# Group statistics in smaller parts, answers laid out by partition and added by TensorE, and a linear context folded into the output weights

### What does this kernel compute?

```python
x = x + conv3x3(_gn(x), f1)                   # group norm over 32 groups of 4 channels
x = x + attention(_gn(x), ...)                # second group norm, on the sum of before
t = tokens(x)
# linear attention, on ln(t)
k = softmax(k, axis=-1)                       # over the tokens of an image
q = softmax(q, axis=-2)                       # over the 16 channels of a head
context = einsum('bhdn,bhen->bhde', k, v)
out = einsum('bhde,bhdn->bhen', context, q)
t = t + einsum('bcl,dc->bld', out, Wout) + bout
t = t + experts_top1(ln(t))                   # 8 experts
t = t + causal_attention(ln(t))
t = t + experts_top2(ln(t))                   # 16 experts: weight0 * answer0 + weight1 * answer1
return images(t)
```

### What does the change do?

The group statistics of images 4 to 15 become two parts, images 4 to 7 before the first scores and images 8 to 15 two at a time in slots 0 to 3 with their group means in slots 5 to 7; the group mean of images 0 to 3 moves between the two row sums of TensorE. An answer row's place in memory goes by partition first. In the last step TensorE adds the second answer through a second product with the identity in place of VectorE's addition, and every second pair is copied out by VectorE. The linear stage multiplies the masked context by the output weights and scales the product by the inverse key sums, instead of scaling the context and projecting afterwards.

```diff
-                        (keep.mean2, keep.rstd2, slice(CHUNK, IMAGES))]
+                        (keep.mean2, keep.rstd2, slice(CHUNK, 2 * CHUNK)),
+                        (keep.mean2, keep.rstd2, slice(2 * CHUNK, IMAGES))]
...
                     filtered.group_means(pe, 0)
-                    filtered.sum_rows(pe)
+                    filtered.sum_rows(pe, 0)
                     filtered.group_means(pe, 1)
+                    filtered.sum_rows(pe, 1)
...
                 for g in slots:
-                    if first and g == rest.start:
-                        filtered.group_means(pe, 2)
+                    if first and g == -8:
+                        filtered.mean_of_groups(pe, 2)
+                    if first and g == -6:
+                        filtered.variance_of_groups(pe, 2)
+                    if first and g == 0:
                         pe.wait_ge(filtered.rows_copied, len(ROWS_BY_PE))
-                        pe.wait_ge(filtered.var_copied, 3)
+                    if first and g == 5:
+                        filtered.mean_of_groups(pe, 3)
+                    if first and g == 7:
+                        filtered.variance_of_groups(pe, 3)
+                    if first and g == 8:
+                        pe.wait_ge(filtered.var_copied, 4)
...
-                    if first and g == rest.start:
-                        filtered.group_stats(dve, 2)
+                    if first and g == -10:
+                        filtered.image_stats(dve, 2, range(CHUNK, 2 * CHUNK))
+                    if first and g == -7:
+                        filtered.group_spread(dve, 2)
+                    if first and g == -5:
+                        filtered.group_variance(dve, 2)
...
+                    if first and 0 <= g < CHUNK:
+                        filtered.image_stats(dve, 3, range(2 * (g + CHUNK), 2 * (g + CHUNK) + 2))
+                    if first and g == 5:
+                        filtered.group_spread(dve, 3)
+                    if first and g == 7:
+                        filtered.group_variance(dve, 3)
...
                 def finish_context(q):
-                    dve.wait_ge(k_inverted, q + 1)
-                    if q > 0:
-                        dve.wait_ge(o_made, q)
+                    if q > 0:
+                        dve.wait_ge(out_folded, q)
                     dve.wait_ge(context_made, q + 1)
-                    for p in range(2):
-                        last = nc.vector.scalar_tensor_tensor(context[:, p, :], tile(bank_o, p), k_rsum[:, p:p + 1],
-                                                              keep.heads_mask[:], ALU.mult, ALU.mult)
-                    last.then_inc(context_ready, 1)
+                    nc.vector.tensor_tensor(context[:], bank_o[:, 0:2 * P].rearrange("p (i c) -> p i c", c=P),
+                                            keep.heads_mask[:].unsqueeze(1).to_broadcast([P, 2, P]), ALU.mult)\
+                        .then_inc(context_ready, 1)
...
-                def copy_o(q):
-                    act.wait_ge(o_made, q + 1)
+                def scale_folded(q):
+                    act.wait_ge(k_inverted, q + 1)
+                    act.wait_ge(out_folded, q + 1)
                     if q > 0:
                         act.wait_ge(y_ready, q)
-                    nc.scalar.activation(oT[:], bank_o[:], ACT.Copy).then_inc(oT_ready, 1)
+                    for p in range(2):
+                        last = nc.scalar.activation(folded[:, p, :], tile(bank_o, 2 + p), ACT.Copy,
+                                                    scale=k_rsum[:, p:p + 1])
+                    last.then_inc(folded_ready, 1)
...
-                    for q in due(g, 41):
-                        copy_o(q)
+                    for q in due(g, 33):
+                        scale_folded(q)
...
-                def heads_out(q):
-                    pe.wait_ge(qT_ready, q + 1)
+                def fold_out(q):
                     pe.wait_ge(context_ready, q + 1)
                     for p in range(2):
-                        cols = slice(p * PIXELS, (p + 1) * PIXELS)
-                        last = nc.tensor.matmul(bank_o[:, cols], context[:, p, :], qT[:, cols], start=True, stop=True)
-                    last.then_inc(o_made, 1)
+                        last = nc.tensor.matmul(tile(bank_o, 2 + p), context[:, p, :], wo[:], start=True, stop=True)
+                    last.then_inc(out_folded, 1)
 
                 def project_out(q):
-                    pe.wait_ge(oT_ready, q + 1)
+                    pe.wait_ge(qT_ready, q + 1)
+                    pe.wait_ge(folded_ready, q + 1)
...
-                        last = nc.tensor.matmul(tile(bank_y, j), tile(oT, j), wo[:], start=True, stop=True)
+                        last = nc.tensor.matmul(tile(bank_y, j), tile(qT, j), folded[:, j // IMG_TILES, :], start=True,
+                                                stop=True)
...
-        iota(self.answer_at[:], [[P, K], [K * P, TILES]], base=0, channel_multiplier=1)\
+        iota(self.answer_at[:], [[1, K], [K, TILES]], base=0, channel_multiplier=TILES * K)\
...
-        source = router.y_rows[0:K * TOKENS, :].rearrange("(i p) c -> p i c", p=P)
+        source = router.y_rows[0:K * TOKENS, :].rearrange("(p i) c -> p i c", p=P)
...
             weigh_second(q)
-            if q > 0:
+            if q % 2 == 1:
                 copy_images(q - 1, 2)
...
-            last.then_inc(self.first_added, 1)
-            dve.wait_ge(self.second_weighted, q + 1)
-            dve.wait_ge(self.first_added, q + 1)
-            nc.vector.tensor_tensor(t[:, tiles, :], t[:, tiles, :], found[:, tiles, 1, :], ALU.add)\
-                .then_inc(self.t_added, 1)
+            last.then_inc(self.t_added, 1)
+            if q > 0 and q % 2 == 0:
+                dve.wait_ge(self.turned, q)
+                nc.vector.tensor_copy(self.images_of(q - 1),
+                                      self.banks[1][:].rearrange("p (b n) -> p b n", n=PIXELS))\
+                    .then_inc(self.copied[q - 1], 1)
...
             pe.wait_ge(self.t_added, q + 1)
+            pe.wait_ge(self.second_weighted, q + 1)
...
-                last = self.nc.tensor.transpose(bank[:, j * P:(j + 1) * P],
-                                                self.keep.t[:, q * PAIR_TILES + j, :], self.keep.ident[:])
+                turned = bank[:, j * P:(j + 1) * P]
+                self.nc.tensor.matmul(turned, self.keep.t[:, i, :], self.keep.ident[:], start=True, stop=False)
+                last = self.nc.tensor.matmul(turned, self.found[:, i, 1, :], self.keep.ident[:], start=False, stop=True)
```

More of the change, by code:

```diff
@@ L213, in invert, with image_stats @@
                     self.rstd_ready)
-    def group_stats(self, dve, part):
-        nc, link, stats, moments, gap = self.nc, self.link, self.stats, self.moments, self.gap
+    def image_stats(self, dve, part, some):
+        nc, stats, moments = self.nc, self.stats, self.moments
         source = self.keep.x1 if part else self.xin
-        mean, _, images = self.of_part[part]
-        if part == 2:
+        images = range(IMAGES)[self.of_part[part][2]]
+        if part == 2 and some[0] == images[0]:
             dve.wait_ge(self.rstd_ready, 2)
-        for i in range(IMAGES)[images]:
+        for i in some:
             if part == 0 and i % CHUNK == 0:
@@ L226, in group_stats, with group_spread @@
             last = nc.vector.bn_stats(stats[:, i, :], source[:, i, :])
-        link(dve, last)
-        for i in range(IMAGES)[images]:
+        self.link(dve, last)
+        for i in some:
             last = nc.vector.bn_aggr(moments[:, i, :], stats[:, i, :])
-        last.then_inc(self.moments_ready, 1)
+        if some[-1] == images[-1]:
+            last.then_inc(self.moments_ready, 1)
+    def group_spread(self, dve, part):
+        nc, link, moments, gap = self.nc, self.link, self.moments, self.gap
+        mean, _, images = self.of_part[part]
         dve.wait_ge(self.mean_ready, part + 1)
@@ L236, in group_stats, with group_variance @@
             .then_inc(self.spread_ready, 1)
+    def group_variance(self, dve, part):
+        images = self.of_part[part][2]
         dve.wait_ge(self.var_ready, part + 1)
         variances = self.bank[:, IMAGES + images.start:IMAGES + images.stop]
-        nc.vector.tensor_scalar(self.spread[:, images], variances, GN_EPS, None, ALU.add).then_inc(self.var_copied, 1)
+        self.nc.vector.tensor_scalar(self.spread[:, images], variances, GN_EPS, None, ALU.add)\
+            .then_inc(self.var_copied, 1)
+    def group_stats(self, dve, part):
+        self.image_stats(dve, part, range(IMAGES)[self.of_part[part][2]])
+        self.group_spread(dve, part)
+        self.group_variance(dve, part)
     def set_taps(self, dve):
@@ L311, in normalize @@
         last.then_inc(self.split_cleared, 1)
-    def group_means(self, pe, part):
[L316 to L322, removed]
@@ L324, in sum_rows, with mean_of_groups @@
-    def sum_rows(self, pe):
-        nc = self.nc
```

(76 more changed lines are left out.)

### What did one profiled run look like?

How to read it: one execution, slowest core, us unless ns; L and a number is a source line. 1 busy time by engine, 2 the same in 40 slices (tenths; PEclk the granted TensorE clock), 3 DMA queues, 4 the chain that set the end, 5 groups by cost and what they waited for, 6 DMA issues and landing times. The chain is left out here.

```text
span 914.8 us, 19380 instructions
## 1 busy us (share of the span) xinstructions
PE 689.2 (75%) x5483; PEld 576.0 (63%) x5484; DVE 538.7 (59%) x1826; ACT 500.0 (55%) x1090; POOL 396.3 (43%) x519
## 2 busy tenths in 40 slices
PE   0647999998747778529993699999998215999963
PEld 0325677766535667419992478877787215999962
DVE  4787788887326787425553577787675221444436
ACT  2632667677625666417761155566566204788846
POOL 4045444431022556425665221155434642888860
PEclk9857999999959898759997699999999656999995
DMA  5033333343035000012213655555542131333319
GB/s 147 0 89 96 101 95 96 97 107 85 2 106 126 18 18 25 24 52 77 69 52 75 148 164 148 142 161 146 150 123 60 38 78 45 96 92 92 92 57 264
DMA packets 111944, 83.61 MB, mean 91 GB/s; under 512 B 23168, under 2 KB 106240, under 8 KB 111872
## 3 DMA queue, kind: packets, MB, share of 16 engines
q1 hardware_dynamic: 103232, 67.72, 28.3%
q0 software_dynamic: 6912, 14.22, 4.8%
q10 hardware_dynamic: 1728, 0.79, 0.4%
HBM read 28.61 MB, written 19.47 MB: 53 GB/s over the span
## 5 line engine op out<-in xcount | busy, mean ns | idle before, releaser
L915 ACT ACTIVATE a_probs<-a_keyed 128x512 f32<-128x512 f32 (+1 forms) x256 | 137.4, 542 | 115.4 <-PE a_keyed L1098 113.3
L2212 POOL DMA_INDIRECT m_y_rows<-m_b_y_now,m_b_answer_at x120 | 117.2, 977 | 57.8 <-issue 46.8
L1078 PE MATMUL a_score<-k_split,q_split 128*128 128x256 f32 (+1 forms) x512 | 137.3, 352 | 2.0 <-DVE a_peak L747 1.8
L2296 PE MATMUL m_b_h<-m_b_xT,m_b_w_now 128*128 128x128 f32 x960 | 130.6, 281 | 0.7 <-ACT m_b_w_now L2238 0.6
L2296 PEld LDWEIGHTS m_b_h<-m_b_xT,m_b_w_now 128*128 128x128 f32 x960 | 120.2, 197 | 1.6 <-issue 1.5
L1098 PE MATMUL a_keyed<-q_split,k_split 128*128 128x256 f32 (+1 forms) x512 | 112.1, 302 | 0.5 <-ACT a_probs L915 0.5
L1861 POOL DMA_INDIRECT m_x_rows<-m_r_rows,m_r_row_to x96 | 94.1, 981 | 41.2 <-issue 22.6
L1078 PEld LDWEIGHTS a_score<-k_split,q_split 128*128 128x128 f32 x512 | 88.1, 197 | 27.8 <-issue 17.4
L747 DVE TENSOR_REDUCE a_peak<-a_score 128x2 f32<-128x512 f32 x128 | 86.2, 685 | 20.4 <-PE a_score L1078 20.0
L747 DVE TENSOR_REDUCE a_chunk_peak<-a_score 128x3 f32<-128x384 f32 x128 | 70.7, 554 | 39.5 <-PE a_score L1078 37.2
L2304 PE MATMUL m_b_y<-m_w_down,m_b_hidT 128*128 x640 | 91.0, 276 | 0.4 <-DVE m_b_y_now L2268 0.3
(11 more groups left out here) (288 smaller groups left out, 1409.1 us busy)
## 6 DMA issues: line engine op xcount, KB each, us to landing
q_split<-a_q_high SPq DMA_DIRECT2D x64, 128.0 KB, 2.4
k_split<-a_k_high SPq DMA_DIRECT2D x64, 128.0 KB, 2.5
q_split<-a_q_low SPq DMA_DIRECT2D x64, 128.0 KB, 2.5
k_split<-a_k_low SPq DMA_DIRECT2D x64, 128.0 KB, 2.4
m_b_x_now<-m_x_rows SPq DMA_DIRECT2D x120, 64.5 KB, 1.8
m_found<-m_y_rows SPq DMA_DIRECT2D x8, 512.0 KB, 7.3
a_probs<-in_x SPq DMA_DIRECT2D x4, 512.0 KB, 5.9
m_w_in<-in_L_ffn_W SPq DMA_DIRECT2D x1, 2048.0 KB
```

The costliest lines, as they stand in the source:

```text
L915: nc.scalar.activation(probs[:, n % HEADS, 0:width], keyed_bank[n % 2][:, 0:width], ACT.Exp, scale=DH ** -0.5).then_inc(probs_ready, 1)
L1078: last = nc.tensor.matmul(bank[:, start:stop], split[0][:, buffer, h, tile * P:(tile + 1) * P], split[1][:, buffer, h, 0:keys], start=not ...
L2212: pool.indirect_dma_start(out=y_rows, out_offset=bass.IndirectOffsetOnAxis(ap=answer_at[i][:], axis=0), in_=y_now[i][:], in_offset=None)\
L2296: last = nc.tensor.matmul(bank_h[i % 2][:, cols], w_now[i % STAGED][:, cols], xT[i][:], start=True, stop=True)
```

### How long did it take before?

| what | value |
|---|---|
| median of 3 runs | 922.3 us |
| profiled execution, its own time | 916.58 us |
| its span in the trace | 914.8 us |
| busy share TensorE / VectorE / ScalarE / GpSimd | 75% / 59% / 55% / 43% |
| 50 to 80 us: TensorE and VectorE busy, granted clock | 17.86 and 22.89 of 30 us, 0.55 |
| 300 to 320 us (linear stage): TensorE, VectorE, ScalarE busy, granted clock | 15.55, 14.92 and 13.19 of 20 us, 0.83 |
| 885 to 915 us (tail): TensorE, VectorE, ScalarE busy, granted clock | 8.92, 14.53 and 14.17 of 30 us, 0.57 |
| loads of the answers in the tail | 8 of 512 KB, 7.3 us median from issue to landing |

### What happened to the run time?

Run time went up by 1.2%.

The changed kernel takes 934.1 us (median of 4 runs, 930.1 to 937.0) against 922.5 us before (4 runs, 920.3 to 924.4): a ratio of 1.0125, 95% interval 1.0088 to 1.0162, so it is slower by about 11.7 us. The profiled executions lie further apart, with spans of 932.4 and 914.8 us, because the profiled one of before was a quick one (916.6 us). Single executions of one kernel differ by several us here, so the timed medians give the sizes and the traces give the places.

The account below looks back on a forecast made before the run. It took the linear stage's loop through all engines as the main cost, with TensorE limiting the tail. 922.3 - 3 + 9 + 2 gave about 930, shaded to 928.0 us, range 916.0 to 937.0.

Parts of the forecast that it names:

- The linear stage: Loop through all engines: normalization waits for the scaling, starts 1.8 us later; net 1.3 us over seven hand-overs, 9 us more.
- the dropped copy and the shorter mask: Linear stage: these return about 0.5 us of the normalization's 1.8 us delay in each hand-over.
- The start: Before the first scores: earlier group mean and fewer statistics together take 3 us off.
- the earlier group mean: Start: VectorE's idle of 5.06 us for it shrinks, but ScalarE's copy and buffer clearing start later, so little counted.
- the statistics: Start: 12 images shrink to 4 before the first scores; 8 of 12 bn_stats (4.01 us for 12) move into attention slots.
- The tail: Last step: TensorE becomes the limit with 16 passes a pair, about 2.0 us back to back, 3.6 us at low clock; 2 us more.
- The layout of the answers: Answer loads in the tail: the new layout only makes loads shorter, for which nothing was taken.
- The shading for slack: Whole kernel: about 930 us lowered to 928 us, since loops often have slack that one period hides.
- The way in which I said it could end faster: Linear loop absorbs the wait while the start gains its full 5 us: 917 us; chance of faster 0.20.

### Why was the prediction right in direction and low in size?

**The main cause.** The change is slower because in the linear stage ScalarE must scale the folded output weights before it may normalize the next pair. It stands still 1.32 us a pair for a product that TensorE issues only behind the router's logits. With that scaling moved by one slot number behind the normalization, and nothing else changed, the kernel took 918.7 us in place of 934.1 us; with the whole linear stage as before it took 920.5 us, so the linear part cost 13.7 us and the rest of the change nets a gain of about 2 us.

**The linear stage: mechanism right, size off.** I had forecast that the normalization would start 1.8 us later and that a pair would take 1.3 us more over seven hand-overs, 9 us. The delay measured 1.9 us (2.42 us behind the start of the copy of the queries, 0.49 us before). At a like clock a pair went from 13.6 us (granted clock 0.87 to 0.88) to 15.4 us (0.89), so 1.8 us and not 1.3; the 0.5 us that the dropped copy and the shorter mask were to return hardly came back. The missing term was the clock. TensorE now idles 2.29 us a pair for the normalized tokens, the granted clock fell to 0.73 to 0.80, and the pair went on to 16.7 to 17.7 us. I had priced the slower clock in the tail and forgotten it in the loop. That it is a cause and no by-product was shown by keeping TensorE busy in its gaps with products that nobody reads: 24 added passes a pair made the kernel 10.3 us faster (923.9 us), with the clock at 1.00 and ScalarE's wait unchanged.

The two shares can be told apart where the clock is 1.00. There the third stretch of the stage took 13.03 us with the linear stage as before and 14.60 us with the changed one and the gaps filled, so the wait alone costs about 1.6 us a pair. The lower clock adds 2.1 to 3.1 us to a late pair of the changed kernel, 14.6 against 16.7 to 17.7 us. The seven stretches of the profiled executions differ by more (113.0 against 93.4 us) than the medians of the whole, because the old stage does not keep its clock in every execution either: in the trace with the old linear stage put back, its last two pairs took 14.1 and 16.0 us at 0.82 and 0.73. The Trainium skill, page "TensorE: Matmul & The Clock Gate", section "HAM oscillation — how this bites in real kernels", describes a loop whose wait in every round sends the clock down again, so that the cost is paid every round. This trace agrees in the pattern: each of the last four pairs ran at 0.73 to 0.80. The page's loop waits 3 to 5 us for a transfer in each round; the longest idle of TensorE in a late pair here is 2.29 us.

**The start: right in sign, half as large as measured.** I took 3 us off. The linear stage began 6.2 us earlier (5.5 to 7.1 us in all seven traces with the new start, against the one trace of before). The term had two parts. For the earlier group mean I counted little, because of a detour by which ScalarE's copy and its clearing of buffers would come later. That was right: VectorE's normalization came 4.6 us earlier, but ScalarE's first copy behind the clearing came at 52.20 us instead of 50.21 us, TensorE stood idle 4.58 us for ScalarE, and the first query projection came only 0.9 us earlier. The part that was too small is the statistics. I sized them by the 8 of 12 images whose instructions move away from the place ahead of the scores, 2.7 of the 4.0 us. From the start of those statistics to the first score it took 9.0 us before and takes 5.2 us now, as TensorE's turning of the second pair no longer stands behind the group mean of twelve images. The first score came 4.7 us and the first peak 7.2 us earlier (64.9 against 72.0 us), since the normalization of the second pair was no longer held by twelve images' statistics. The last peak of the stage came 5.4 us earlier, so about 2 us of that were given back on the way, where the eight images now stand; no run shows this part by itself.

**The tail: right.** I said that TensorE becomes the limit, at about 2.0 us a pair once its clock is up, with 3.6 us for a pair at the low clock in which it starts, and 2 us in all. It takes 1.96 us a pair where it was 1.85 us, and 3.76 us for the first pair, at a granted clock of 0.50. So most of the loss is made by the first pair. Where the low clock lasted longer, the tail did too: with the old linear stage put back into the changed kernel the clock was still 0.60 in the second pair, and the tail took 24.7 us. From the first weighted answer to the end there are 23.8 us where there were 21.3 us, and with the old arithmetic and copies put back into the changed kernel 21.3 us again. Sixteen passes with an identity replace four transposes, and they cost more than the addition that VectorE no longer makes. The timed runs did not resolve it: that kernel took 936.7 us, with a slower linear stage.

**The layout of the answers: right to take nothing.** The loads did not become shorter: from issue to landing they took 7.4 us where they took 7.3 us (medians). The eight were issued within 4.00 us instead of 11.21 us, but the first one landed as late as ever (4.1 us from its issue to the first weighing in both traces) and the tail did not start earlier.

**The sum.** Forecast: -3 + 9 + 2, shaded to 928 us. Measured: about -6, +13.7 and +2.5 to +3.4, which makes +10 to +11 and agrees with 934.1 against 922.5 us. Two errors of opposite sign partly cancelled: the start gained 3 us more than forecast and the linear stage lost about 5 us more. The shading for slack pointed the wrong way, as the loop absorbed nothing of the wait and had a clock that could fall. The way in which I said it could end faster, a loop that absorbs the wait while the start gains its full 5 us, came true in its second half only.

### What carries over to other kernels?

In a software pipeline with fixed lists, the place of an instruction can weigh more than its length: ask of every one that is moved ahead what it waits for and what stands behind it in its engine's list, and move it behind the work that starts the next round. In a loop that runs through all engines, a new wait can be paid a second time, by lowering TensorE's clock; so take its price from rows at the lower level too. Before handing an addition to TensorE as a second product with the identity, count passes: fp32 products were two instructions each here, a transpose one.

### What did the runs show of the hardware that was not expected?

- More work made the kernel faster: 24 unused passes a pair in the linear stage took the granted clock from 0.73 to 0.80 up to 1.00 and the kernel from 934.1 to 923.9 us. Five products in one gap did a part of it: the seven stretches of the stage took 107.0 us, between 113.0 us without filling and 101.1 us with both gaps filled, and the kernel 928.8 us.
- The same five products did nothing for the clock with the scaling behind the normalization (0.87 with and without them).
- An idle of 2.29 us in each pair, beside one of about 1.7 us, went with a clock of 0.73 to 0.80. With the same instructions in the other order TensorE idles 0.35 us at the first of the two places, and the clock is 0.87.
- Loads of 512 KB whose rows lie together in memory are issued in 0.44 us each (median) where they took 1.57 us with rows of 512 bytes apart, yet their median time to landing stayed, 7.4 against 7.3 us (6.1 to 7.6 us in the seven traces with the new layout).
- In the tail TensorE's clock was 0.50 throughout with four transposes a pair and gaps of 0.73 us between pairs. With 16 passes a pair and no gap it was 1.00 from the second pair on. So four times as many passes made such a pair only 0.11 us longer.
